# ScalarE and VectorE take x1 of group one between the two halves of the first w1

## The chip, the cores and the metric

The kernel runs on one core of a Trainium2 chip. The metric is the device time of one execution in microseconds (us). The core has five engines that run side by side and meet through semaphores: TensorE (PE; its weight loads are listed as PEld), VectorE (DVE), ScalarE (ACT), GpSimd (POOL) and SyncE (SP), which issues nearly all of the DMA transfers. The inputs are fixed by the reference's seed; all is float32.

## The reference

x is 8 batches of 128 rows of 512. Four layers are applied, each added to its input:

```python
x = x + (x @ W0.T + bias0 + lora0)      # lora0: rank 16, adapter picked per batch
x = x + einsum('bsi,boi->bso', x, w1[id1[b]])   # a 512x512 weight picked per batch
x = x * (1 + sigmoid(conv(mean of x over the first length[b] features)))
x = x + (x @ W3.T + bias3 + scale * lora3)      # lora3: rank 16, adapter and scale picked per batch
```

## The kernel before, in words

**Split operands.** A matmul takes fp32r operands. For precision each operand is split into hi (a rounded copy, made by ScalarE) and lo (the remainder, made by VectorE as full minus hi), and TensorE does three products: hi*hi, lo*hi, hi*lo. "raise" names ScalarE's half of a split and "lower" VectorE's. Before the split GpSimd adds the identity to each weight, so that `x + x @ W` is one product.

**Layer 0** works on two groups of four batches. Its result x1 is kept transposed: features on partitions, four column blocks (oc = 0 to 3) of 128 features, each in a PSUM bank of its own. For a group TensorE does the products of W0, the low-rank part down (`low_rank0`, line 577), and the low-rank part up (`add_low_rank0`, line 587), which closes the four banks one by one and raises `l0_done`. ScalarE then reads a bank with the bias into x1T_hi (line 336), VectorE into x1T_lo (line 445).

The banks are eight, and `bank[0]` is used twice: for column 0 of the first group ("group one" below and in the title) and for column 3 of the second. So TensorE's `layer0_column(3)` (lines 565 to 567, three matmuls for each of four chunks) waits for the first x1T_lo of the first group (`x1T_lo_ready` 1).

**Layer 1** takes w1 of one batch, loaded in two halves of 512 KB. For each half GpSimd adds the identity (line 249), ScalarE raises (`raise_w1`, line 305), VectorE lowers (`lower_w1`, line 408, the line of all of VectorE's subtractions), and TensorE (lines 603, 604, 608) multiplies. The w1 of batch 0 has tiles of its own (w_raw, w_hi, w_lo in the profile's names). That of batch 1 lies in the tiles of x of the first group, so the profile calls it x_raw, x_hi, x_lo; batch 2 in those of the second group, batch 3 in those of W0. Layer 1 of batch 0 waits for all four x1T_lo and for both halves.

**Layers 2 and 3.** The result of layer 1 goes to SBUF (x2, line 346), is transposed by TensorE (line 618), split (x2T, lines 352 and 408), summed under the mask (line 459), convolved over the features (line 628); layer 3 has lines 640, 641, 648 for W3, and the low-rank part in lines 663 (down; its result is split into h_cat) and 651 (up).

**Order.** Each engine runs one list of instructions in the order in which its function writes them; nothing reorders them. TensorE's order around the change is: layer 0 of the first group, column 0 of the second, low rank of the first, column 1, `add_low_rank0(0)`, columns 2 and 3, low rank of the second, layer 1 of batch 0, `add_low_rank0(1)`, layer 1 of batch 1, and then layer 3 of batch b and layer 1 of batch b + 2 in turn. GpSimd adds the identity to w1 of batch 0, to the four chunks of W3 and to w1 of batch 1, then makes the first a3 split (a_scaled, a_cat), and goes on with w1 of batch 2. The load of w1 of batch 1 waits for the split of the fifth adapter of layer 0; that of batch 3 waits for all eight (`b0_lo_ready` 8).

Of the kernel before, what the change touches and what calls it, by code (L numbers as in the profile page):

```python
# [24 lines left out]
def layers_kernel(nc, xT, len_dram, id0, id1, id3, w0T, bias0, ab0, w1T, conv_w, w3T, bias3, ab3, out):  # L25
# [3 lines left out]
    with ctx:  # L29
# [92 lines left out]
        def half_of(w, half):  # L122
            return w[:, 2 * half:2 * half + 2, :]
# [154 lines left out]
        def _(act):  # L278
# [14 lines left out]
            def raise_w3(c):  # L293
                act.wait_ge(w3_plus_i, c + 1)
                nc.scalar.copy(w3_hi[:, c, :], w3_raw[:, c, :]).then_inc(w3_hi_ready, 1)

            def raise_w1(b, half):
                act.wait_ge(w1_plus_i, 2 * b + half + 1)
                if b == 1:
                    act.wait_ge(low0_done, 1)  # L300
                if b in (2, 3):
                    act.wait_ge(low0_done, 2)
                if b >= 4:
                    act.wait_ge(l1_done, b - 3)
                nc.scalar.copy(half_of(w1_hi[b % 4], half), half_of(w1_raw[b % 4], half)).then_inc(w1_hi_ready, 1)  # L305
# [14 lines left out]
            def raise_h0(g):  # L320
                act.wait_ge(low0_done, g + 1)
                if g == 1:
                    act.wait_ge(l0_done, C)
                nc.scalar.copy(h0_cat[0:2 * G, :], ps_low[0:2 * G, :]).then_inc(h0_hi_ready, 1)
# [7 lines left out]
            def raise_x1T(g, oc):  # L332
                act.wait_ge(l0_done, C * g + oc + 1)
                if g == 0 and oc == 0:
                    act.wait_ge(bias0_loaded, DMA)
                nc.scalar.activation(x1T_hi[g][:, oc, :], ps_l0[g][oc][:, :], ACT.Identity,
                                     bias=bias0_cols[:, oc:oc + 1]).then_inc(x1T_hi_ready, 1)
# [36 lines left out]
                raise_a0(b)  # L374
                raise_b0(b)
            raise_h0(0)
            for half in range(2):
                raise_w1(0, half)
            for oc in range(C):
                raise_x1T(0, oc)  # L380
            for c in range(C):
                raise_w3(c)
            raise_h0(1)
# [22 lines left out]
        def _(dve):  # L406
            def subtract(out_, full, hi):
                return nc.vector.tensor_tensor(out_, full, hi.bitcast(F32), ALU.subtract)  # L408
# [10 lines left out]
            def lower_b0(b):  # L419
                dve.wait_ge(b0_hi_ready, b + 1)  # L420
                subtract(b0_cat[0:G, b, :], ab0_raw[b][0:G, B_COLS], b0_cat[0:G, b, :]).then_inc(b0_lo_ready, 1)
# [9 lines left out]
            def lower_w1(b, half):  # L431
                dve.wait_ge(w1_hi_ready, 2 * b + half + 1)
                subtract(half_of(w1_lo[b % 4], half), half_of(w1_raw[b % 4], half), half_of(w1_hi[b % 4], half)).then_inc(w1_lo_ready, 1)

            def lower_h0(g):
                dve.wait_ge(h0_hi_ready, g + 1)
                subtract(h0_cat[2 * G:LOW, :], ps_low[G:2 * G, :], h0_cat[G:2 * G, :]).then_inc(h0_lo_ready, 1)
# [5 lines left out]
            def lower_x1T(g, oc):  # L443
                dve.wait_ge(x1T_hi_ready, C * g + oc + 1)
                nc.vector.scalar_tensor_tensor(out=x1T_lo[g][:, oc, :], in0=ps_l0[g][oc][:, :], scalar=bias0_cols[:, oc:oc + 1],  # L445
                                               in1=x1T_hi[g][:, oc, :].bitcast(F32), op0=ALU.add, op1=ALU.subtract).then_inc(x1T_lo_ready, 1)
# [59 lines left out]
            for b in range(GROUP + 1, B):  # L506
                lower_a0(b)
            lower_h0(0)
            for half in range(2):
                lower_w1(0, half)  # L510
            for oc in range(C):
                lower_x1T(0, oc)
            for b in range(GROUP + 1, B):
                lower_b0(b)
            for c in range(C):
# [223 lines left out]
```

## Time and profile before

| | before |
|---|---|
| median of 3 runs | 98.95 us (98.65 to 98.96) |
| profiled execution, its own time | 99.07 us |
| its span in the profile | 97.5 us |
| PE busy | 90.7 us (93%) |
| DVE busy | 68.2 us (70%) |
| ACT busy | 54.4 us (56%) |
| POOL busy | 52.4 us (54%) |
| granted TensorE clock | full speed (2.4 GHz) over the whole span |
| DMA | 19.78 MB, mean 203 GB/s |

Busy shares are means over the whole span. They say which engine is close to being the bound, but what a change is worth is read at its place: who waits there, for whom, and what the waiting engine does next. The chain that ended last gives 64% of the span to PE and 17% to DMA, the latter at the start.

### The profile page before, as it was taken

How to read it: one execution, taken by the hardware profiler on the slowest of the kernel's cores; microseconds unless marked ns; L12 is line 12 of the kernel's file. 1: busy time of each engine (PE TensorE's matmuls, PEld its weight loads, DVE VectorE, ACT ScalarE, POOL GpSimd, SP SyncE). 2: the span in 40 equal slices, each digit the busy share in tenths (PEclk: the TensorE clock that was granted, in tenths of full speed). 3: DMA queues.
4: the chain of work that ended last, by engine and by line, in shares of the span. 5: the costliest groups of instructions: out<-in, count | busy, mean ns of one | idle time of the engine just before them, and what ended most of it. 6: DMA issues, size and time to landing. Idle time of an engine off the chain costs nothing.

```text
span 97.5 us, 1676 instructions
## 1 busy us (share of the span) xinstructions
PE 90.7 (93%) x514; PEld 74.6 (77%) x514; DVE 68.2 (70%) x116; ACT 54.4 (56%) x100; POOL 52.4 (54%) x66
## 2 busy tenths in 40 slices
PE   3989999999994999999999999999999999999960
PEld 3756888888982898988788888888888888888830
DVE  2042779999339999999997876886877867714530
ACT  2345449995449809996565457448448447235200
POOL 5840220000267599989999695693892921915000
PEclk9999999999999999999999999999999999999999
DMA  1899998897999998973127949648551060110203
GB/s 34 236 296 262 333 398 314 264 291 237 303 206 347 420 388 276 306 298 94 37 86 170 350 175 284 254 143 289 235 177 54 6 219 4 58 56 0 88 19 108
DMA packets 8942, 19.78 MB, mean 203 GB/s; under 512 B 998, under 2 KB 2278, under 8 KB 8934
## 3 DMA queue, kind: packets, MB, share of 16 engines
q1 hardware_dynamic: 8688, 19.54, 60.1%
q0 software_dynamic: 96, 0.01, 1.0%
q10 hardware_dynamic: 150, 0.13, 0.4%
q8 instruction: 4, 0.07, 0.3%
q14 instruction: 4, 0.03, 0.1%
HBM read 17.58 MB, written 2.10 MB: 202 GB/s over the span
## 4 chain that ended last, share of the span: by engine, by line
PE 64%; DMA 17%; SPq 6%; DVE 3%; ACT 2%; issue 2%; POOL 2%; DVEq 1%
DMA w_raw<-w0T_dram 9%; PE bank L640 9%; PE bank L603 8%; DMA w_raw<-w1T_dram 8%; PE bank L648 8%; PE bank L641 8%; PE bank L604 8%; PE bank L608 7%; PE bank L663 4%; PE bank L618 4%; PE bank L651 2%; PE bank L577 2%; PE bank L587 2%; SPq L157 2%; SPq L144 1%
## 5 line engine op out<-in xcount | busy, mean ns | idle before, releaser
L408 DVE TENSOR_TENSOR x_lo<-x_raw,x_hi 128x512 fp32r<-128x512 f32 (+1 forms) x16 | 15.9, 1016 | 9.2 <-ACT x_hi L287 8.0
L243 POOL TENSOR_TENSOR b_cat<-ab_raw,b_cat 32x512 fp32r<-32x512 f32 x8 | 13.9, 1741 | 13.3 <-ACT b_cat L318 13.3
L408 DVE TENSOR_TENSOR w_lo<-w_raw,w_hi 128x512 fp32r<-128x512 f32 (+1 forms) x16 | 15.9, 1004 | 4.8 <-ACT w_hi L305 4.8
L249 POOL TENSOR_TENSOR w_raw<-w_raw,identity_halo 128x256 f32<-128x256 f32 x8 | 6.2, 781 | 14.0 <-DMA w_raw<-w1T_dram 14.0
L640 PE MATMUL bank<-w_hi,x2T_hi 128*128 128x512 f32 x32 | 13.6, 426 | 0.0
L641 PE MATMUL bank<-w_lo,x2T_hi 128*128 128x512 f32 x32 | 12.6, 393 | 0.0
L305 ACT CAST w_hi<-w_raw 128x1024 fp32r<-128x1024 f32 x8 | 8.4, 1048 | 3.8 <-POOL w_raw L249 3.8
L249 POOL TENSOR_TENSOR x_raw<-x_raw,identity_halo 128x256 f32<-128x256 f32 x8 | 9.0, 1136 | 1.5 <-DMA x_raw<-w1T_dram 1.5
L352 ACT CAST x2T_hi<-bank 128x512 fp32r<-128x512 f32 x8 | 4.7, 587 | 8.8 <-PE bank L618 8.8
L648 PE MATMUL bank<-w_hi,x2T_lo 128*128 128x512 f32 x32 | 8.8, 396 | 0.0
L222 POOL TENSOR_TENSOR w_raw<-w_raw,identity_halo 128x128 f32<-128x128 f32 x8 | 5.0, 635 | 6.4 <-DMA w_raw<-w0T_dram 6.0
L305 ACT CAST x_hi<-x_raw 128x1024 fp32r<-128x1024 f32 x8 | 8.4, 1050 | 0.1
L358 ACT ACTIVATE gate<-bank,inv_length 128x1 f32<-128x1 f32 x8 | 2.1, 262 | 10.6 <-PE bank L628 10.6
L459 DVE SCALAR_TENSOR_TENSOR masked<-position,length,w_raw 128x512 f32<-128x512 f32 x8 | 6.6, 827 | 1.9 <-ACT w_raw L346 1.9
L408 DVE TENSOR_TENSOR x2T_lo<-bank,x2T_hi 128x512 fp32r<-128x512 f32 x8 | 5.5, 689 | 3.3 <-ACT x2T_hi L352 3.3
L565 PE MATMUL bank<-x_hi,w_hi 128*128 128x512 f32 x16 | 6.5, 405 | 1.2 <-DVE x1T_lo L445 1.2
L474 DVE SCALAR_TENSOR_TENSOR w_raw<-bank,gate_plus,bias_rows 128x512 f32<-128x512 f32 (+1 forms) x9 | 6.1, 689 | 1.8 <-PE bank L651 1.6
L648 PEld LDWEIGHTS bank<-w_hi,x2T_lo 128*128 128x128 f32 x32 | 5.9, 188 | 1.3
L603 PE MATMUL bank<-x_hi,x1T_hi 128*128 128x512 f32 x16 | 6.7, 420 | 0.0
L603 PE MATMUL bank<-w_hi,x1T_hi 128*128 128x512 f32 x16 | 6.7, 416 | 0.0
L641 PEld LDWEIGHTS bank<-w_lo,x2T_hi 128*128 128x128 f32 x32 | 6.1, 190 | 0.7
L640 PEld LDWEIGHTS bank<-w_hi,x2T_hi 128*128 128x128 f32 x32 | 6.0, 189 | 0.7
(84 smaller groups left out, 225.3 us busy)
## 6 DMA issues: line engine op xcount, KB each, us to landing
w_raw<-w1T_dram SPq DMA_DIRECT2D x8, 512.0 KB, 5.8
x_raw<-w1T_dram SPq DMA_DIRECT2D x8, 512.0 KB, 6.0
ab_raw<-ab_dram SPq DMA_DIRECT2D x8, 288.5 KB, 4.6
out_dram<-w_raw SPq DMA_DIRECT2D x7, 256.0 KB, 2.1
w_raw<-ab_dram SPq DMA_DIRECT2D x6, 288.0 KB, 5.4
x_raw<-xT_dram SPq DMA_DIRECT2D x5, 256.0 KB, 8.9
w_raw<-w0T_dram SPq DMA_DIRECT2D x4, 256.0 KB, 6.0
w_raw<-w3T_dram SPq DMA_DIRECT2D x4, 256.0 KB, 5.9
```

Source lines behind the costliest of these rows:

```text
L243: nc.gpsimd.tensor_tensor(b_lo, ab3_raw[0:G, b % 2, B_COLS], b_lo.bitcast(F32), ALU.subtract).then_inc(b3_lo_ready, 1)
L249: nc.gpsimd.tensor_tensor(d, d, identity.unsqueeze(1).broadcast_to([P, 2, P]), ALU.add).then_inc(w1_plus_i, 1)
L305: nc.scalar.copy(half_of(w1_hi[b % 4], half), half_of(w1_raw[b % 4], half)).then_inc(w1_hi_ready, 1)
L408: return nc.vector.tensor_tensor(out_, full, hi.bitcast(F32), ALU.subtract)
L459: nc.vector.scalar_tensor_tensor(out=masked[:, :], in0=position[:, :], scalar=length[:, b:b + 1], in1=x2[b % 2], op0=ALU.is_lt, op1=ALU.mu ...
L565: nc.tensor.matmul(ps, w0_hi[:, c, rows], x_hi[1][:, c, :], start=(c == 0), stop=False)
L603: nc.tensor.matmul(ps, hi[:, c, rows], w1_hi[b % 4][:, c, :], start=(c == 0), stop=False)
L604: nc.tensor.matmul(ps, hi[:, c, rows], w1_lo[b % 4][:, c, :], start=False, stop=False)
L608: last = nc.tensor.matmul(ps, lo[:, c, rows], w1_hi[b % 4][:, c, :], start=False, stop=(c == C - 1))
L640: nc.tensor.matmul(ps, hi[:, tokens(c)], w3_hi[:, c, :], start=(c == 0), stop=False)
L641: nc.tensor.matmul(ps, hi[:, tokens(c)], w3_lo[:, c, :], start=False, stop=False)
L648: nc.tensor.matmul(ps, lo[:, tokens(c)], w3_hi[:, c, :], start=False, stop=False)
```

## The change

In ScalarE's list and in VectorE's, the four instructions of x1T of the first group now stand between the first and the second half of w1 of batch 0; before, they stood behind both halves. No other engine's list is touched, and no wait is added or removed.

```diff
--- before.py
+++ after.py
@@ -374,10 +374,10 @@
                 raise_a0(b)
                 raise_b0(b)
             raise_h0(0)
-            for half in range(2):
-                raise_w1(0, half)
+            raise_w1(0, 0)
             for oc in range(C):
                 raise_x1T(0, oc)
+            raise_w1(0, 1)
             for c in range(C):
                 raise_w3(c)
             raise_h0(1)
@@ -506,10 +506,10 @@
             for b in range(GROUP + 1, B):
                 lower_a0(b)
             lower_h0(0)
-            for half in range(2):
-                lower_w1(0, half)
+            lower_w1(0, 0)
             for oc in range(C):
                 lower_x1T(0, oc)
+            lower_w1(0, 1)
             for b in range(GROUP + 1, B):
                 lower_b0(b)
             for c in range(C):
```

ScalarE's list at this place, before and then after. w1_hi is the raised half of w1 of batch 0, x1T_hi_0 the raised x1 of the first group, read out of banks 0 to 3; b0_cat and h0_cat belong to the low-rank part of layer 0.

```order
L312 CAST b0_cat<-w0_raw 96x512
L324 CAST h0_cat<-bank_6 64x512
L305 CAST w1_hi<-w1_raw 128x1024 x2
L336 ACTIVATE x1T_hi_0<-bank_0,bias0_cols 128x512
L336 ACTIVATE x1T_hi_0<-bank_1,bias0_cols 128x512
L336 ACTIVATE x1T_hi_0<-bank_2,bias0_cols 128x512
L336 ACTIVATE x1T_hi_0<-bank_3,bias0_cols 128x512
```

```order
L312 CAST b0_cat<-w0_raw 96x512
L324 CAST h0_cat<-bank_6 64x512
L305 CAST w1_hi<-w1_raw 128x1024
L336 ACTIVATE x1T_hi_0<-bank_0,bias0_cols 128x512
L336 ACTIVATE x1T_hi_0<-bank_1,bias0_cols 128x512
L336 ACTIVATE x1T_hi_0<-bank_2,bias0_cols 128x512
L336 ACTIVATE x1T_hi_0<-bank_3,bias0_cols 128x512
L305 CAST w1_hi<-w1_raw 128x1024
```

The second copy of w1_hi has moved from ahead of the four x1T_hi to behind them.

VectorE's list at this place, before and then after. Behind the moved part stand the lower halves of the last three adapters of layer 0 (b0_cat), of W3 (w3_lo), of the second group's low-rank product (h0_cat) and of w1 of batch 1 (x_lo_0).

```order
L408 TENSOR_TENSOR w1_lo<-w1_raw,w1_hi 128x1024 x2
L445 SCALAR_TENSOR_TENSOR x1T_lo_0<-bank_0,bias0_cols,x1T_hi_0 128x512
L445 SCALAR_TENSOR_TENSOR x1T_lo_0<-bank_1,bias0_cols,x1T_hi_0 128x512
L445 SCALAR_TENSOR_TENSOR x1T_lo_0<-bank_2,bias0_cols,x1T_hi_0 128x512
L445 SCALAR_TENSOR_TENSOR x1T_lo_0<-bank_3,bias0_cols,x1T_hi_0 128x512
L408 TENSOR_TENSOR b0_cat<-w0_raw,b0_cat 32x512 x3
L408 TENSOR_TENSOR w3_lo<-w3_raw,w3_hi 128x512 x4
L408 TENSOR_TENSOR h0_cat<-bank_6,h0_cat 32x512
L408 TENSOR_TENSOR x_lo_0<-x_raw_0,x_hi_0 128x1024 x2
```

```order
L408 TENSOR_TENSOR w1_lo<-w1_raw,w1_hi 128x1024
L445 SCALAR_TENSOR_TENSOR x1T_lo_0<-bank_0,bias0_cols,x1T_hi_0 128x512
L445 SCALAR_TENSOR_TENSOR x1T_lo_0<-bank_1,bias0_cols,x1T_hi_0 128x512
L445 SCALAR_TENSOR_TENSOR x1T_lo_0<-bank_2,bias0_cols,x1T_hi_0 128x512
L445 SCALAR_TENSOR_TENSOR x1T_lo_0<-bank_3,bias0_cols,x1T_hi_0 128x512
L408 TENSOR_TENSOR w1_lo<-w1_raw,w1_hi 128x1024
L408 TENSOR_TENSOR b0_cat<-w0_raw,b0_cat 32x512 x3
L408 TENSOR_TENSOR w3_lo<-w3_raw,w3_hi 128x512 x4
L408 TENSOR_TENSOR h0_cat<-bank_6,h0_cat 32x512
L408 TENSOR_TENSOR x_lo_0<-x_raw_0,x_hi_0 128x1024 x2
```

The second w1_lo has moved in the same way; what stands behind it keeps its order.

## Rows read from the trace of the kernel before

**Rows 1.** Waits, 24 to 56 us: us in total, times, longest us.

```profile
PE bank L565 <- DVE x1T_lo L445: 1.2, 1, 1.2
```

**Rows 2.** Chain that ended last, in order of time: start us, us, what.

```profile
47.70 0.31 PE bank L651
...
93.83 0.25 PE bank L651
```

**Rows 3.** Stretches: each engine's busy us, granted clock, DMA share, GB/s.

```profile
45.00:50.00 5.00, 5.00 (x31) 4.00 (x30) 4.91 (x8) 3.28 (x7) 4.84 (x5) 1.00 0.20 62
```

**Rows 4.** Timeline of TensorE: start us, us, operation [idle before it].

```profile
25.42 1.90 PE L587 MATMUL bank<-h_cat,b_cat 96*128 96x128 f32 x16
...
29.75 0.39 PE L567 MATMUL bank<-x_hi,w_lo 128*128 128x512 f32 x1
31.39 0.50 PE L565 MATMUL bank<-x_hi,w_hi 128*128 128x512 f32 x1 [1.25 <-DVE x1T_lo L445]
31.73 0.40 PE L566 MATMUL bank<-x_lo,w_hi 128*128 128x512 f32 x1
...
36.18 0.45 PE L603 MATMUL bank<-w_hi,x1T_hi 128*128 128x512 f32 x1
...
42.17 0.60 PE L618 MATMUL bank<-identity_halo,w_raw 128*128 128x128 f32 x4
...
45.15 0.22 PE L663 MATMUL bank<-x2T_hi,a_cat 128*64 128x128 f32 x1
...
47.54 0.47 PE L651 MATMUL bank<-b_cat,h_cat 96*128 96x512 f32 x1
```

**Rows 5.** Timeline of ScalarE.

```profile
25.41 1.05 ACT L305 CAST w_hi<-w_raw 128x1024 fp32r<-128x1024 f32 x1 [2.02 <-POOL w_raw L249]
28.25 1.05 ACT L305 CAST w_hi<-w_raw 128x1024 fp32r<-128x1024 f32 x1 [1.79 <-POOL w_raw L249]
29.20 2.41 ACT L336 ACTIVATE x1T_hi<-bank,bias_cols 128x512 fp32r<-128x512 f32 x4
36.38 0.58 ACT L324 CAST h_cat<-bank 64x512 fp32r<-64x512 f32 x1 [2.70 <-PE bank L577]
36.86 1.05 ACT L305 CAST x_hi<-x_raw 128x1024 fp32r<-128x1024 f32 x1
```

**Rows 6.** Timeline of VectorE.

```profile
29.33 1.22 DVE L408 TENSOR_TENSOR w_lo<-w_raw,w_hi 128x1024 fp32r<-128x1024 f32 x1 [1.61 <-ACT w_hi L305]
30.58 2.73 DVE L445 SCALAR_TENSOR_TENSOR x1T_lo<-bank,bias_cols,x1T_hi 128x512 fp32r<-128x512 f32 x4
33.23 1.87 DVE L408 TENSOR_TENSOR b_cat<-w_raw,b_cat 32x512 fp32r<-32x512 f32 x3
35.03 2.48 DVE L408 TENSOR_TENSOR w_lo<-w_raw,w_hi 128x512 fp32r<-128x512 f32 x4
37.54 0.69 DVE L408 TENSOR_TENSOR h_cat<-bank,h_cat 32x512 fp32r<-32x512 f32 x1
38.26 1.23 DVE L408 TENSOR_TENSOR x_lo<-x_raw,x_hi 128x1024 fp32r<-128x1024 f32 x1
39.40 1.42 DVE L408 TENSOR_TENSOR x_lo<-x_raw,x_hi 128x1024 fp32r<-128x1024 f32 x1
40.85 0.75 DVE L445 SCALAR_TENSOR_TENSOR x1T_lo<-bank,bias_cols,x1T_hi 128x512 fp32r<-128x512 f32 x1
...
44.17 0.68 DVE L408 TENSOR_TENSOR x2T_lo<-bank,x2T_hi 128x512 fp32r<-128x512 f32 x1
...
47.11 0.28 DVE L408 TENSOR_TENSOR h_cat<-bank,h_cat 32x128 fp32r<-32x128 f32 x1
```

**Rows 7.** Timeline of GpSimd.

```profile
32.10 0.64 POOL L249 TENSOR_TENSOR x_raw<-x_raw,identity_halo 128x256 f32<-128x256 f32 x1 [0.92 <-DMA x_raw<-w1T_dram]
33.34 4.68 POOL L249 TENSOR_TENSOR x_raw<-x_raw,identity_halo 128x256 f32<-128x256 f32 x1 [0.60 <-DMA x_raw<-w1T_dram]
...
38.34 1.39 POOL L236 TENSOR_TENSOR a_cat<-a_scaled,zero 128x128 fp32r<-128x128 f32 x1
```

## The prediction

> **What bounds the kernel now.** I read the time first. The profiled execution took 99.07 us with a span of 97.5 us, so 1.57 us lie around the span; the median of the three timed runs is 98.95, 0.12 less. Then the waits between 24 and 56 us, where the moved instructions stand. TensorE has one wait worth a change: the third column of group one, line 565, waits for VectorE's first x1T_lo [rows 1]. In the order of time, the chain of waits comes to this place through the load of w1 and through GpSimd, ScalarE and VectorE, and from the end of that wait to its last matmul, at 93.83 us, it stays on TensorE [rows 2]. So a microsecond taken from that wait counts in full, as long as no other operand comes late. The stretches say who could be late: from 45 to 50 us VectorE is busy 4.91 of 5.00 [rows 3], and from 29.33 its instructions follow one another [rows 6]. TensorE is the bound, VectorE runs close behind it, and that decides how much of the gain survives.
>
> **The wait that goes.** Now ScalarE copies the first half of w1 (batch 0) at 25.41 to 26.46, waits for GpSimd, copies the second half at 28.25 to 29.30, and only then turns to x1T [rows 5]. VectorE follows: the second w1_lo at 29.33 for 1.22, the first x1T_lo at 30.58, done about 31.33 (0.75, as the later one [rows 6]). TensorE's last matmul of column two starts at 29.75 and the next would start 0.23 later, at 29.98; it starts at 31.39, and the one after it 0.34 later instead of 0.23 [rows 4]. The wait costs 1.41 + 0.11 = 1.52 us.
>
> After the change x1T_hi comes right behind the copy that ends at 26.46. Its input is there: the sixteen matmuls of line 587 start at 25.42 and take 1.90 in all, so the first four, which are column 0, end at about 26.0 [rows 4]. Four x1T_hi take 2.41 [rows 5], one about 0.6 us, so the first is ready at about 27.05. VectorE's w1_lo of the first half runs 26.49 to 27.71, and its first x1T_lo 27.74 to 28.49. TensorE needs it at 29.98. It is there 1.5 us early, so the whole 1.52 goes. What the change delays is the second half of w1: ScalarE copies it at about 28.75 to 29.8 (GpSimd had it ready before 28.25), VectorE splits it after the four x1T_lo, at 30.4 to 31.64. TensorE wants it in layer 1 of batch 0, whose first matmul is now at 36.18 [rows 4] and then at about 34.7. It is covered by three microseconds. The change adds no instruction and no DMA; SyncE's and GpSimd's orders are as before. The load of w1 for batch 3 waits for b0_lo 8 and so is issued some 1.6 us earlier, behind the loads needed first: I cost it at nothing.
>
> **What is late next.** VectorE's block of w1_lo and four x1T_lo began at 29.33 and the b_cat behind it at 33.23, 3.90 later [rows 6]. After the change the same work begins at 27.74, b_cat at 31.64: VectorE is 1.59 ahead. The four w3_lo then end at 37.51 - 1.59 = 35.92 (35.03 + 2.48 before). Their inputs don't hold them: ScalarE turns to W3 at about 29.8, and VectorE gets there at 33.4.
>
> The next piece is w1 of batch 1, and it goes through GpSimd. Its first half was added at 32.10 in 0.64 while VectorE did x1T_lo, which reads PSUM and one SBUF tile. Its second half started at 33.34 and took 4.68, while VectorE did b_cat and w3_lo, which read two SBUF tiles each; it ended at 38.02, 0.51 after the last w3_lo, while VectorE was in h_cat, again from PSUM [rows 6, 7]. I read this as: the add doesn't get through while VectorE streams two SBUF tiles, and h_cat doesn't hold it. With VectorE 1.59 ahead, 32.10 no longer lies in x1T_lo but in b_cat (31.64 on). So now the first half is held too: until 35.92 + 0.51 = 36.43, instead of 32.74. ScalarE is free for it after h_cat (36.38 and 0.58 before, 1.52 earlier now: 35.44) but must wait, and copies at 36.46 to 37.51 instead of 36.86 to 37.91. VectorE's x_lo of this half starts at 37.54 instead of 38.26: its lead shrinks from 1.59 to 0.72. The second half is added behind the first, 0.63 later, when VectorE has only h_cat or nothing: 37.06; ScalarE copies it at 37.41 to 38.46 and VectorE goes straight on. Its second x_lo took 1.42 beside GpSimd, 0.20 over the plain 1.22 [rows 6], so between 0 and 0.1 of lead may come back: I take 0.75.
>
> The Trainium skill, page "SBUF — State Buffer", section "Who interferes with whom", states that a VectorE instruction with two SBUF inputs contends with a GpSimd instruction that reads SBUF, and one with at most one SBUF input does not. By that rule the add at 32.10 moves from an open stretch into a closed one, and the trace agrees (0.64 against 4.68). Without such a hold the sum would be 1.52, not 0.75. The same section has the pair held for the whole instruction; read by the letter, GpSimd would get in at the next boundary between two instructions, and that is the second case below.
>
> **Where TensorE then meets VectorE.** Each operand against its matmul, with TensorE 1.52 ahead and VectorE 0.75 ahead:
> - Layer 1 of batch 1 needs its second w1_lo for the two matmuls ahead of the transposes, 0.23 apart: 42.17 - 0.46 - 1.52 = 40.19 [rows 4]; it is done at about 40.1. No wait.
> - The transposes at 42.17 need the first x1T_lo of group two: 40.85 + 0.75 - 0.75 = 40.85 [rows 6] against 40.65. The lead falls to about 1.3.
> - The low-rank matmuls at 45.15 need x2T_lo: 44.17 + 0.68 - 0.75 = 44.10 against 43.85. The lead falls to about 1.05.
> - Line 651 at 47.54 needs h3_lo: 47.11 + 0.28 = 47.39 before, 0.15 ahead of it; and its step in the chain was 0.31 where the last one's is 0.25 [rows 2], so its weights were already just in time or 0.06 late. Here TensorE's lead can't exceed VectorE's: 0.75.
> - From 50 us on VectorE waits for others in each batch, and TensorE sets the pace to the end. The tail behind 93.83 is unchanged.
>
> The sum: 99.07 - 0.75 = 98.3 for a profiled execution, 98.2 on the scale of the median. Bounds: VectorE keeps all of its lead and TensorE gains 1.52 (97.4); or its lead is used up before 47.39 and TensorE gains 0 (98.95). I take the value between because the rows with the same instructions side by side (4.68, 0.51) give it.
>
> **Rivals.**
> *GpSimd gets in earlier.* The add of the first half slips in at a boundary between two b_cat or w3_lo. For it: a_cat on GpSimd started at 38.34 and ended at 39.73, at the boundary between the two x_lo (38.26 + 1.23 = 39.49), and the second x_lo grew by 0.20 [rows 6, 7]. Against it: the add of 33.34 passed six boundaries without getting in. Then two adds cost VectorE 0.2 each, its lead is 1.59 - 0.4 = 1.2, and line 651 follows: 98.95 - 1.2 = 97.75.
>
> *VectorE's lead is lost whole.* If h_cat holds GpSimd too, the first add ends 0.51 behind h_cat (36.64), at 37.15, ScalarE copies to 38.23 and x_lo starts at 38.26, exactly as before: no gain, 98.95. Against it stands the 38.02, inside h_cat.
>
> *Slower.* One mechanism, at the x_lo of batch 1 near 38.3. As in the case before x_lo can't start ahead of 38.26; GpSimd, which has done both adds by 37.8, starts its a_cat at about 38.2, just ahead of x_lo instead of just behind it, and holds VectorE for the 0.2 by which x_lo grew on such a meeting, twice (a_hi and a_lo): 0.4 us, and line 651 passes it on in full, 99.35. It decides from x_lo starting after 38.4. For it: GpSimd's short operations stand exactly there. Against it: it needs the case above first.
>
> *It doesn't do what it says.* If the first half of w1 landed 1.5 us later, x1T_lo would again miss 29.98. Nothing in the order of the loads moves before 30 us, so I give this little.
>
> **Chances.** Forecast (gain 0.4 to 1.0) 0.60, GpSimd in earlier (1.0 to 1.52) 0.20, lead lost 0.10, slower 0.06, not as it says or a gain of about 0.35 0.04. What this measurement can tell from no change is about 0.3%, 0.3 us. Faster by more: 0.60 + 0.20 + 0.03 = 0.83; within it 0.10; slower 0.07. The range takes both upper cases and the bottom of the forecast with the spread of the runs shown (0.3 us): 97.45 to 98.7.
>
> **What would show it.** Right: no wait of line 565 for x1T_lo, column three at 29.98; the first x1T_lo near 27.74; the add of x_raw at 32.10 now about 4.3 long and ending near 36.4; ScalarE waiting for GpSimd before its copy to x_hi; VectorE idle for about 0.9 before x_lo at 37.5; short TensorE waits at lines 618, 663 and 651; layer 3 from 50 us on about 0.75 earlier. Wrong: if the add of 32.10 ends before 35 us the gain is near 1.2 or above; if x_lo starts at 38.26 or later, or GpSimd's a_cat runs ahead of it, the gain is nothing or less; and if line 651 doesn't wait though VectorE's lead is under 1 us, my reading of that point is wrong.

## The result: slower by 1.8%

The changed kernel took 100.42 us (median of 6 runs, 100.25 to 100.95) where the kernel before took 98.80 in the same session (6 runs, 97.95 to 99.17): ratio 1.0183, 95% interval 1.0134 to 1.0232, clearly above 1. The forecast was 98.2 with 97.45 to 98.7 and a chance of 0.83 of faster: the sign was wrong, and the time lies far outside the range. The profiled execution took 100.66 us with a span of 99.1.

The ratios leave out executions of a kernel that lie more than 1.5% above its fastest, and here much of the spread comes from what this document is about, so each verdict also gives the median of all runs. Over the four later sessions the kernel before ran from 97.41 to 101.27 with medians of 98.90, 98.47, 98.86 and 98.76. The changed kernel ran in the first session (1.62 above the kernel before at the median) and in the second (0.98 above); a version measured in another session is compared with it over the kernel before of its own session.

TensorE's timeline of the changed kernel (start us, us, operation), from the warm-ups on:

```profile
6.24 2.08 PE L549 MATMUL bank<-x_hi,w_hi 128*128 128x512 f32 x4
8.12 1.91 PE L552 MATMUL bank<-x_lo,w_hi 128*128 128x512 f32 x4
9.82 1.52 PE L555 MATMUL bank<-x_hi,w_lo 128*128 128x512 f32 x4
11.19 1.07 PE L549 MATMUL bank<-x_hi,w_hi 128*128 128x512 f32 x4
...
26.80 1.90 PE L587 MATMUL bank<-h_cat,b_cat 96*128 96x128 f32 x16
...
31.36 0.39 PE L565 MATMUL bank<-x_hi,w_hi 128*128 128x512 f32 x1
...
39.21 2.00 PE L587 MATMUL bank<-h_cat,b_cat 96*128 96x128 f32 x16 [0.25 <-DVE h_cat L408]
...
42.51 0.60 PE L618 MATMUL bank<-identity_halo,w_raw 128*128 128x128 f32 x4
...
46.77 0.25 PE L663 MATMUL bank<-x2T_hi,a_cat 128*64 128x128 f32 x1 [1.02 <-issue]
...
49.17 0.44 PE L651 MATMUL bank<-b_cat,h_cat 96*128 96x512 f32 x1
```

Against [rows 4]: the wait of column three is gone, but the column begins at 31.36 where it began at 31.39. TensorE came 1.38 us later to line 587 (26.80 for 25.42), which ate what the wait gave back; the cause is in the first rows, where eight matmuls of layer 0 take 1.9 to 2.1 us for four instead of 1.07. The transposes of line 618 are 0.34 late, line 663 is 1.62 late (46.77 for 45.15), line 651 is 1.63 late (49.17 for 47.54), and the end is 1.6 late. So nearly all of the loss arises between 42.5 and 46.8 us, at a wait of 1.02 at line 663, which the trace puts down to no engine, and at the 0.3 for which the weight load of line 628 waits for the masked sum. VectorE's timeline says what it was:

```profile
28.12 0.75 DVE L445 SCALAR_TENSOR_TENSOR x1T_lo<-bank,bias_cols,x1T_hi 128x512 fp32r<-128x512 f32 x1 [1.13 <-ACT x1T_hi L336]
...
30.79 1.53 DVE L408 TENSOR_TENSOR w_lo<-w_raw,w_hi 128x1024 fp32r<-128x1024 f32 x1
32.24 1.12 DVE L408 TENSOR_TENSOR b_cat<-w_raw,b_cat 32x512 fp32r<-32x512 f32 x1
...
36.72 1.12 DVE L408 TENSOR_TENSOR w_lo<-w_raw,w_hi 128x512 fp32r<-128x512 f32 x1
37.76 0.67 DVE L408 TENSOR_TENSOR w_lo<-w_raw,w_hi 128x512 fp32r<-128x512 f32 x1
38.47 0.69 DVE L408 TENSOR_TENSOR h_cat<-bank,h_cat 32x512 fp32r<-32x512 f32 x1
...
42.91 1.83 DVE L459 SCALAR_TENSOR_TENSOR masked<-position,length,w_raw 128x512 f32<-128x512 f32 x1
...
45.99 0.68 DVE L408 TENSOR_TENSOR x2T_lo<-bank,x2T_hi 128x512 fp32r<-128x512 f32 x1
```

And GpSimd's, beside it:

```profile
30.60 0.64 POOL L249 TENSOR_TENSOR x_raw<-x_raw,identity_halo 128x256 f32<-128x256 f32 x1 [0.85 <-DMA x_raw<-w1T_dram]
31.88 0.94 POOL L249 TENSOR_TENSOR x_raw<-x_raw,identity_halo 128x256 f32<-128x256 f32 x1 [0.64 <-DMA x_raw<-w1T_dram]
32.78 0.74 POOL L230 TENSOR_TENSOR a_scaled<-ab_raw 128x64 f32<-128x64 f32 x1
33.60 0.73 POOL L236 TENSOR_TENSOR a_cat<-a_scaled,zero 128x128 fp32r<-128x128 f32 x1
34.41 0.79 POOL L238 TENSOR_TENSOR a_cat<-a_scaled,a_cat 128x128 fp32r<-128x128 f32 x1
35.16 1.08 POOL L249 TENSOR_TENSOR x_raw<-x_raw,identity_halo 128x256 f32<-128x256 f32 x1
...
42.90 1.29 POOL L243 TENSOR_TENSOR b_cat<-ab_raw,b_cat 32x512 fp32r<-32x512 f32 x1 [5.61 <-ACT b_cat L318]
```

In [rows 6, 7] the second add of w1 of batch 1 took 4.68 and VectorE's seven subtractions took 4.28 (33.23 to 37.51). Now the same add takes 0.94, GpSimd goes on to five more operations by 37.3, and the same seven subtractions take 6.19 (32.24 to 38.43): subtractions of 1.12 for 0.67, each beside a GpSimd operation. VectorE began these seven, called the run below, 1 us earlier than before and ended it 0.92 later. Then GpSimd, idle for 5.61 us, starts its b_cat at 42.90, and VectorE's masked sum, due at 42.91, takes 1.83 for 0.74 (its like in the profile of the kernel with GpSimd held, below). x2T_lo ends at 46.67 instead of 44.85, and line 663, which needs it, starts at 46.77.

### The profile page after: what moved, and what is told of

Its sections match the earlier page's. It is cut to its first block, busy times and chain, and to the rows that moved or that the text cites. A ratio compares the mean times of both kernels' runs of the same rounds, so it can differ in the third digit from the quotient of the medians.

```text
span 99.1 us, 1676 instructions
## 1 busy us (share of the span) xinstructions
PE 92.8 (94%) x514; PEld 76.0 (77%) x514; DVE 70.6 (71%) x116; ACT 54.3 (55%) x100; POOL 48.4 (49%) x66
## 4 chain that ended last, share of the span: by engine, by line
PE 77%; DVE 11%; DMA 4%; ACT 2%; issue 2%; DVEq 1%; POOL 0%; POOLq 0%
PE bank L640 9%; PE bank L648 7%; PE bank L641 7%; PE bank L603 7%; PE bank L604 7%; PE bank L608 6%; DVE w_lo L408 5%; PE bank L549 5%; PE bank L552 4%; PE bank L663 4%; PE bank L555 4%; DMA w_raw<-w0T_dram 4%; PE bank L618 4%; DVE x1T_lo L445 3%; DVE b_cat L408 3%; PE bank L587 2%
## 5 line engine op out<-in xcount | busy, mean ns | idle before, releaser
L408 DVE TENSOR_TENSOR x_lo<-x_raw,x_hi 128x512 fp32r<-128x512 f32 (+1 forms) x16 | 15.3, 974 | 8.6 <-ACT x_hi L287 7.5
L408 DVE TENSOR_TENSOR w_lo<-w_raw,w_hi 128x512 fp32r<-128x512 f32 (+1 forms) x16 | 17.2, 1088 | 2.2 <-ACT w_hi L305 2.2
L249 POOL TENSOR_TENSOR w_raw<-w_raw,identity_halo 128x256 f32<-128x256 f32 x8 | 5.4, 685 | 13.0 <-DMA w_raw<-w1T_dram 13.0
L459 DVE SCALAR_TENSOR_TENSOR masked<-position,length,w_raw 128x512 f32<-128x512 f32 x8 | 7.7, 963 | 2.0 <-ACT w_raw L346 2.0
L249 POOL TENSOR_TENSOR x_raw<-x_raw,identity_halo 128x256 f32<-128x256 f32 x8 | 6.2, 781 | 1.5 <-DMA x_raw<-w1T_dram 1.5
L230 POOL TENSOR_TENSOR a_scaled<-ab_raw 128x64 f32<-128x64 f32 x8 | 6.6, 829 | 0.0
```

The source lines that it names most:

```text
L230: nc.gpsimd.tensor_tensor(a_scaled[:, :, :], a_in, ab3_raw[:, b % 2, C * R + D:].unsqueeze(2).broadcast_to([P, C, R]), ALU.mult).then_inc( ...
L249: nc.gpsimd.tensor_tensor(d, d, identity.unsqueeze(1).broadcast_to([P, 2, P]), ALU.add).then_inc(w1_plus_i, 1)
L459: nc.vector.scalar_tensor_tensor(out=masked[:, :], in0=position[:, :], scalar=length[:, b:b + 1], in1=x2[b % 2], op0=ALU.is_lt, op1=ALU.mu ...
```

## The experiments

Four kinds of theory were tried. *Clock*: TensorE's late full speed is the loss. *Ports*: GpSimd's operations between VectorE's subtractions are the loss. *Landing*: there was mostly no wait to win. *Entry*: what decides whether GpSimd gets in.

**What repeats.** Both kernels once more, unchanged, and both with one edit:

```diff
-WARM_UPS = 10
+WARM_UPS = 14
```

after_again, the changed kernel. 

> The changed kernel once more, unchanged, to see what repeats. Two causes are in its first profile: TensorE ran its first 12 to 14 layer-0 matmuls at half pace (0.42 us apart instead of 0.23, 1.38 us late into column 0 of group two), and VectorE lost its lead between 30 and 46 us to GpSimd, whose operations stood beside its own (three w3_lo of about 1.1 us instead of 0.6, masked 1.83 instead of 0.74). Theory A (clock): the late rise of the clock is a draw of each execution; then this profile may show the early rise, with line 587 at 25.4 and a span near 97.3, and the single times spread over more than 1 us (97.5 to 100.5). Theory B (order of GpSimd and VectorE): the times repeat at 100.3 to 100.9 whatever the clock does, and masked is again about 1.8 us with a TensorE wait of more than 1 us at line 663.

Measured: median 99.88 (6 runs, 98.20 to 101.46), ratio 1.0107 (0.9962 to 1.0252). Its seven subtractions take 6.23, masked 1.83, the wait at line 663 is 1.01: theory B in the profile, though the times spread as A says, and the interval no longer excludes 1.

before_again, the kernel before. 

> The kernel before once more, unchanged. Theory A: of its executions some rise late too, so that the times spread from 98 to 100, and a late profile has line 587 at 26.8 instead of 25.4. Theory B: the times stay within 97.9 to 99.2 and the add of x_raw is again near 4.7 us.

Measured: median 98.54 (12 runs, 97.51 to 100.28), ratio 1.0033 (0.9973 to 1.0093): the times spread as A says, and the add is held as B says. Its profile has a span of 96.0, no wait of TensorE at all between 20 and 56 us, and this (GpSimd, then VectorE):

```profile
24.30 0.64 POOL L249 TENSOR_TENSOR w_raw<-w_raw,identity_halo 128x256 f32<-128x256 f32 x1 [12.75 <-DMA w_raw<-w1T_dram]
25.66 0.64 POOL L249 TENSOR_TENSOR w_raw<-w_raw,identity_halo 128x256 f32<-128x256 f32 x1 [0.71 <-DMA w_raw<-w1T_dram]
...
31.59 4.60 POOL L249 TENSOR_TENSOR x_raw<-x_raw,identity_halo 128x256 f32<-128x256 f32 x1 [0.63 <-DMA x_raw<-w1T_dram]
```

```profile
26.07 2.67 DVE L408 TENSOR_TENSOR w_lo<-w_raw,w_hi 128x1024 fp32r<-128x1024 f32 x2 [1.84 <-ACT w_hi L305]
28.76 0.75 DVE L445 SCALAR_TENSOR_TENSOR x1T_lo<-bank,bias_cols,x1T_hi 128x512 fp32r<-128x512 f32 x1
```

This is what the second profile found: the second half of w1 is added 1.36 us behind the first, both w1_lo follow one another without a gap, and x1T_lo is done at 29.51, before TensorE asks. In the profile that the forecast rests on the two adds stood 2.61 apart (24.74 and 27.35). In the seventeen other profiles of this study they stand 1.19 to 2.12 apart; of the kernels with the old order only one of these (2.11 apart) has any wait at line 565, 0.5 us on its weight load. In four of the six other profiles of the old order TensorE also came to line 587 0.7 to 1.8 us later than 25.42, which hides such a wait too; before_again (25.54) is the clean one. The wait that the change removes was mostly not there.

after_w14, the changed kernel. 

> The changed kernel with 14 instead of 10 warm-up matmuls ahead of layer 0 (they last till about 7.9 us at half pace, 1.7 us into the time of chunk 0, which has slack before chunk 1's operands arrive near 9.6). If the clock then rises before layer 0, line 587 comes at about 25.4 to 25.8. Theory A: the span falls to about 97.5 to 98, near the kernel before. Theory B: line 587 comes earlier but the wait at line 663 grows by as much, and the time stays at 100.2 or above.

before_w14, the kernel before. 

> The kernel before with 14 instead of 10 warm-up matmuls, the partner of the run above. Both theories: 98.5 to 99.3, since four more warm-ups cost little of the path (chunk 1 waits for its operands until about 9.6 us). Theory A: it equals after_w14 within 0.3 us or is 1 us slower than it. Theory B: after_w14 is 1 to 2 us slower than this.

Measured: 99.40 (12 runs, 98.04 to 101.47), ratio 1.0044 (0.9983 to 1.0105), and 98.28 (14 runs, 97.46 to 100.75), ratio 1.0000 (0.9952 to 1.0047). The medians are 1.1 apart, as theory B expected. In the profile of the changed kernel layer 0 runs at full pace and line 587 comes at 25.38; the wait at 663 is still 1.01, and the span 97.3 against 99.1. The profiled execution of its partner took 100.44: the seven subtractions take 5.89, masked 1.84, line 663 waits 1.00. So the kernel before has this loss too, now and then, and the clock is a part of the excess (about 0.5 us between medians of 99.88 and 99.40, well inside the spread), not all of it.

**Taking GpSimd out of the way.** One line in GpSimd's list:

```diff
+            pool.wait_ge(w3_lo_ready, C)
             add_identity_w1(1)
             split_a3(0)
```

after_pool_waits. 

> The changed kernel, with one wait added: GpSimd begins its adds of w1 of batch 1 only when VectorE has done all four w3_lo. So GpSimd can't run beside VectorE's b_cat and w3_lo. Theory ports (VectorE's b_cat and w3_lo take turns with GpSimd's operations and lose about 2 us, which the kernel before mostly escapes because its add is held out): VectorE's seven subtractions are again 0.60 us apart, h_cat at about 36.0, no 1.8 us masked, no wait at line 663; the time is 98.0 to 98.6, 1.5 to 2 us under the changed kernel in the same session. Theory clock (the late rise of TensorE's clock is what costs): the time stays where the changed kernel's is, 99.9 or more, since the wait doesn't touch the first 12 us.

before_pool_waits. 

> The kernel before with the same added wait, the partner of the run above: it makes certain what its fast executions do by themselves. Theory ports: no execution near 100.5 is left, median 98.3 to 98.9 (add of w1 of batch 1 ends later than in the first profile, at about 38.8), and the changed kernel with the wait is 0.5 to 1.0 us faster than this one: the gain that was predicted. Theory clock: the spread of 97.4 to 100.7 stays, and the two kernels with the wait differ as the two without it.

Measured: 98.92 (6 runs, 98.54 to 99.15), ratio 1.0130 (1.0097 to 1.0163), and 98.79 (6 runs, 98.37 to 99.24), ratio 1.0128 (1.0090 to 1.0167); the two kernels are equal. The first is 0.45 above the kernel before of its session at the median, where the changed kernel was 0.98 and 1.62 above. Its profiled execution took 98.98 against 100.66, though its layer 0 ran at half pace (2.07, 1.91 and 1.54 for four matmuls) and line 587 came at 26.80, both as in the changed kernel's first profile. VectorE's subtractions are 0.60 apart again, and no matmul waits from 20 to 56 us (weight loads do, for 0.4 and 0.2). The wait has a price of its own: both kernels are 1.3% above the best executions of the kernel before, and in the profile the adds start only at 36.30 and VectorE idles 0.56 ahead of x_lo. Ports over clock; but the second half of the expectation, a gain of 0.5 to 1.0 between the two, failed.

The same two with 14 warm-ups, to have the clock out as well. after_w14_pool_waits: 

> The changed kernel with 14 warm-ups (clock at full rate before layer 0) and GpSimd waiting for the four w3_lo before its adds of w1 of batch 1 (no meeting with VectorE's subtractions). Both disturbances found so far are then out. Theory old (the forecast: 1.5 us of wait at line 565 go, 0.75 stays as gain): this is 0.5 to 1.0 us faster than its partner below. Theory landing (the wait at line 565 was there only because the second half of w1 landed 2.6 us behind the first in that one execution; mostly it lands 1.2 to 1.4 behind, and then there is neither a wait nor idle time of VectorE to win): the two are equal within 0.3 us. Both: no execution above 99, median 97.3 to 98.2.

before_w14_pool_waits: 

> The kernel before with the same two edits, the partner of the run above. Theory old: 0.5 to 1.0 us slower than it, with a wait of TensorE at line 565. Theory landing: equal within 0.3 us, no such wait or one under 0.3 us, median 97.3 to 98.2.

Measured: 98.33 (12 runs, 97.66 to 98.96) and 98.89 (12 runs, 97.88 to 100.83), ratios to the kernel before 0.9980 (0.9935 to 1.0026) and 1.0014 (0.9953 to 1.0075). The profiles have neither a wait at 565 nor a difference: spans 97.0 and 96.8. The medians differ by 0.56 in favour of the change, but 98.40 and 98.63 of the profiled executions and the overlapping intervals don't settle that as a gain. Landing is borne out by the missing wait; equality within 0.3 isn't shown. One expectation failed that bears on the argument: none of these executions should have passed 99, yet in the old order five of twelve took 99.2 to 100.8 with GpSimd held out of the run. None of the five was profiled, so the kernel before has late executions with a cause that stays open, and its spread can't be put down to GpSimd alone.

**Fewer meetings.** The same wait one line lower, behind the two adds, so that at most two operations of GpSimd can meet the run:

```diff
             add_identity_w1(1)
+            pool.wait_ge(w3_lo_ready, C)
             split_a3(0)
```

With 14 warm-ups, after_w14_a3_waits: 

> The changed kernel with 14 warm-ups, and GpSimd waits for the four w3_lo behind its two adds of w1 of batch 1, ahead of the a3 split. At most two GpSimd operations, not seven, can then meet VectorE's b_cat and w3_lo. Theory ports (each GpSimd operation that gets between two subtractions costs VectorE 0.2 to 0.5 us): the span from the first b_cat to h_cat is 4.3 (nothing gets in) to 5.3 us (two get in), against 6.2 in the changed kernel; no masked of 1.8 us; median 97.3 to 98.5, about 1 us under the changed kernel with 14 warm-ups. Rival (what slows VectorE is its own late start, not GpSimd): the time stays at 99.4.

before_w14_a3_waits: 

> The kernel before with the same two edits. Theory ports: its rare slow executions (99.8 to 100.8 with 14 warm-ups) are gone and its median is 97.4 to 98.2; equal to its partner within 0.4 us. Rival: as the kernel before with 14 warm-ups, 97.5 to 100.8.

Measured: 98.07 (12 runs, 97.72 to 99.32), ratio 0.9949 (0.9913 to 0.9985), the only one of the seventeen ratios here whose interval lies below 1 (one of seventeen may do so by chance), and 98.24 (12 runs, 97.52 to 99.11), ratio 0.9997 (0.9943 to 1.0051). With 10 warm-ups, after_a3_waits: 

> The changed kernel with 10 warm-ups as given and GpSimd waiting for the four w3_lo behind its two adds of w1 of batch 1. With 14 warm-ups and this wait it was at 98.07. Theory ports alone: 98.1 to 98.9, so that nearly all of the excess of the changed kernel (100.4, 99.9) was GpSimd's seven operations. Rival clock: 99.2 or more, since TensorE's clock rises late in most executions with 10 warm-ups (1.4 us).

before_a3_waits: 

> The kernel before with 10 warm-ups and the same wait ahead of the a3 split. Theory ports: 97.5 to 99.1, its executions above 99.5 gone, within 0.4 us of its partner. Rival clock: the spread of 97.4 to 100.7 of the kernel before stays.

Measured: 98.37 (12 runs, 97.62 to 99.19), ratio 0.9973 (0.9922 to 1.0025), and 98.58 (12 runs, 97.61 to 99.52), ratio 0.9960 (0.9908 to 1.0013). With 10 warm-ups and this one line the changed kernel is 0.39 under the kernel before instead of 0.98 to 1.62 above it. Rival clock expected 99.2 or more. The second run tells nothing of late executions, since the kernel before itself stayed at 99.41 or less beside it. The profile of after_a3_waits shows the dose: two adds get in, and the seven subtractions take 5.19 (31.14 to 36.33), 0.9 over the free run, all of it in b_cat, where the adds are:

```profile
31.14 2.78 DVE L409 TENSOR_TENSOR b_cat<-w_raw,b_cat 32x512 fp32r<-32x512 f32 x3
33.85 2.48 DVE L409 TENSOR_TENSOR w_lo<-w_raw,w_hi 128x512 fp32r<-128x512 f32 x4
```

**The collision at 42.9 us.** after_sum_later:

```diff
-            sum_x2(0)
             for oc in range(2, C):
                 lower_x1T(1, oc)
+            sum_x2(0)
```

> The changed kernel with one VectorE instruction moved: the first masked sum (line 459, two tiles in SBUF) stands behind the last two x1T_lo instead of ahead of them, so that GpSimd's b_cat, which starts in the same hundredth of a microsecond, runs beside x1T_lo (PSUM). Theory ports: masked is 0.74 to 0.9 long instead of 1.83, x2T_lo comes about 1.0 us earlier, the wait at line 663 goes from 1.0 us to 0.3 or less, and the time falls by 0.7 to 1.1 us against the changed kernel. Rival (the lead was lost before 41 us, the collision only adds idle time that TensorE has anyway): the time changes by less than 0.3 us.

Measured: 99.64 (6 runs, 99.27 to 100.21), ratio 1.0219 (1.0179 to 1.0259). Line 663 no longer waits; line 628, which needs the sum, waits 0.46 instead. The time is 1.17 above the kernel before of its session, between the 0.98 and 1.62 of the changed kernel, so the expected gain of 0.7 to 1.1 isn't shown. In the profile masked was still 1.12 long, and the seven subtractions took 6.64: the collision stands in the traces, but its share of the time stays open.

**Moving less.** after_one lets only the first x1T pass, on both engines:

```diff
+            raise_x1T(0, 0)
+            raise_w1(0, 1)
-            for oc in range(C):
+            for oc in range(1, C):
                 raise_x1T(0, oc)
-            raise_w1(0, 1)
```

> Only the first of the four x1T stands between the two halves of w1, on ScalarE and on VectorE; the other three stay behind, as in the kernel before. TensorE's wait at line 565 needs only that first one. VectorE's b_cat then begins about 1 us later than in the changed kernel, so more of the adds of w1 of batch 1 meet x1T_lo (PSUM) as before. Theory ports: the line 565 wait is gone as in the changed kernel, and how the time comes out depends on whether GpSimd's second add is held out; 97.5 to 98.3 if it is held, 99 to 99.8 if it isn't. Theory clock: as the changed kernel, 99.9.

Measured: 99.15 (12 runs, 97.57 to 100.34), ratio 0.9998 (0.9946 to 1.0051). The profiled execution (98.47) had GpSimd's second add held for 4.77 us and a free run of 4.29. That x1T_lo stands there again takes the loss away in part of the executions; the wide spread fits both outcomes of the race, though only one was profiled.

**What decides who gets in.** Two kernels that move nothing but the meeting. after_gate is the changed kernel with GpSimd held until the second w1_lo is done:

```diff
+            pool.wait_ge(w1_lo_ready, 2)
             add_identity_w1(1)
             split_a3(0)
```

> The changed kernel with one wait: GpSimd begins its adds of w1 of batch 1 only when VectorE has done the second w1_lo (w1_lo_ready 2), which holds it by at most 0.9 us. Theory entry (GpSimd gets in at the end of the long 128x1024 subtraction that the change puts ahead of b_cat; if its add arrives within the run of 128x512 and 32x512 subtractions instead, it is held out to the end of the run): the add now arrives just behind the start of the first b_cat, takes 4 us or more, the seven subtractions stay 0.60 us apart (b_cat to h_cat 4.3 us instead of 6.2), masked 0.74, and the median falls from 100 to 98.2 to 98.9. Rival alternation (GpSimd and VectorE take turns whenever both have work; lock-outs were chance): VectorE's run is again near 6 us, masked 1.8, median 99.6 or more.

Measured: 98.29 (12 runs, 97.57 to 99.15), ratio 1.0027 (0.9978 to 1.0076). VectorE's timeline, then GpSimd's (the added line of code moves VectorE's line numbers up by one):

```profile
29.58 1.22 DVE L409 TENSOR_TENSOR w_lo<-w_raw,w_hi 128x1024 fp32r<-128x1024 f32 x1
30.71 1.88 DVE L409 TENSOR_TENSOR b_cat<-w_raw,b_cat 32x512 fp32r<-32x512 f32 x3
32.52 2.48 DVE L409 TENSOR_TENSOR w_lo<-w_raw,w_hi 128x512 fp32r<-128x512 f32 x4
...
40.67 0.74 DVE L460 SCALAR_TENSOR_TENSOR masked<-position,length,w_raw 128x512 f32<-128x512 f32 x1
```

```profile
30.87 5.22 POOL L249 TENSOR_TENSOR x_raw<-x_raw,identity_halo 128x256 f32<-128x256 f32 x2 [1.46 <-DVE w_lo L409]
```

The first add starts at 30.87, 0.16 behind the first b_cat, and is held to the end of the run, past six boundaries; the run takes 4.29, masked 0.74, and TensorE waits for nobody, although its first four matmuls of layer 0 were at half pace here too (2.07). A wait that holds GpSimd for at most 1.46 us puts the kernel 0.47 under the kernel before of its session instead of 0.98 to 1.62 above it, a difference of 1.5 to 2.1 us. Rival alternation expected 99.6 or more.

vector_only is the kernel before with VectorE's half of the change and not ScalarE's:

```diff
-            for half in range(2):
-                lower_w1(0, half)
+            lower_w1(0, 0)
             for oc in range(C):
                 lower_x1T(0, oc)
+            lower_w1(0, 1)
```

> Only VectorE's half of the change: its four x1T_lo stand between the two w1_lo, ScalarE's order is that of before. x1T_lo then can't start before ScalarE's second w1_hi and first x1T_hi, about 28.5 to 30, so the second w1_lo stands at about 31.3 to 32.5, under the arrival of GpSimd's second add (31.9). Theory entry: GpSimd gets in at its end, VectorE's b_cat to h_cat is 5.5 us or more and the median is 99.3 to 100.5, as slow as the whole change though nothing is gained at line 565. Rival (the loss comes from ScalarE's half, by the later second w1_hi): 98.5 to 99, as before.

Measured: 100.84 (6 runs, 100.39 to 101.44), ratio 1.0232 (1.0162 to 1.0302), as slow as the whole change, and 2.55 us above after_gate in the same session (VectorE first, then GpSimd):

```profile
31.86 1.21 DVE L408 TENSOR_TENSOR w_lo<-w_raw,w_hi 128x1024 fp32r<-128x1024 f32 x1
32.99 2.63 DVE L408 TENSOR_TENSOR b_cat<-w_raw,b_cat 32x512 fp32r<-32x512 f32 x3
35.55 3.64 DVE L408 TENSOR_TENSOR w_lo<-w_raw,w_hi 128x512 fp32r<-128x512 f32 x4
```

```profile
32.10 1.47 POOL L249 TENSOR_TENSOR x_raw<-x_raw,identity_halo 128x256 f32<-128x256 f32 x1 [0.58 <-DMA x_raw<-w1T_dram]
```

GpSimd's add arrives in the long subtraction, waits it out and finishes at 33.57, across the start of the first b_cat; from there the two alternate and the run takes 6.20. The rival, that ScalarE's half of the change brings the loss, fails.

Of the eighteen profiles, the four of the pool_waits kernels hold GpSimd out of the run altogether; the other fourteen sort without exception:

| at the start of VectorE's first b_cat | profiles | seven subtractions, us |
|---|---|---|
| one of GpSimd's adds is under way | 8: after, after_again, after_w14, after_sum_later, vector_only, before_w14, and after_a3_waits and before_a3_waits | 5.89 to 6.64 (5.03 and 5.19 where the wait stops GpSimd behind its adds) |
| none is; the next arrives within the run | 6: before, before_again, after_one, after_gate, and both a3 kernels with 14 warm-ups | 4.28 to 4.29 |

In the old order x1T_lo stands ahead of b_cat and the first add passes beside it in 0.64; it takes an arrival in the last 0.64 us to be under way at the start. In the new order a two-input subtraction of 1.22 us stands there, at about 30 to 32 us, where the adds mostly arrive (the first at 30.3 to 31.4 in eleven of the thirteen profiles where nothing holds it, the second 1.2 to 1.3 behind it), and an add that arrives in it is stretched to its end and beyond. Where nothing holds the adds, one is under way at the start in six of seven profiles with all four x1T_lo ahead of the second w1_lo, and in two of five of the old order.

Being under way at the start is what counts, not when a later add comes. In after_again the first add crosses the start of the run at 31.30. GpSimd then waits 0.49 for data, and the second add, begun at 32.37 inside the run, gets in behind one subtraction (0.67) and takes 1.18:

```profile
31.08 0.80 POOL L249 TENSOR_TENSOR x_raw<-x_raw,identity_halo 128x256 f32<-128x256 f32 x1 [0.88 <-DMA x_raw<-w1T_dram]
32.37 1.18 POOL L249 TENSOR_TENSOR x_raw<-x_raw,identity_halo 128x256 f32<-128x256 f32 x1 [0.49 <-DMA x_raw<-w1T_dram]
```

In after_gate an add begun inside the run, where none had crossed its start, is held past six.

## Why the prediction was wrong, point by point

**What bounds the kernel.** TensorE as the bound and VectorE close behind held. That the wait at line 565 is worth 1.52 us in the median was the first failure: the number was right for the one execution profiled and stands in no other. I named a later landing as a way in which the change might do nothing, but not that this execution was itself the late one: the gap of 2.61 us between the two adds was in the waits (GpSimd's second wait for w1), and I took it for the kernel's. The arrival of w1 of batch 1 at 32.10 was this execution's too: in the twelve other profiles in which nothing holds it, the first add starts at 30.32 to 31.96.

**The wait that goes.** It goes; in the first profile of the changed kernel the clock used the room: 1.38 us late at line 587. In this order ScalarE's x1T_hi also stands first in line behind line 587, so TensorE's late start reached VectorE, which it did not before. The waits between 24 and 58 us:

```profile
ACT x1T_hi L336 <- PE bank L587: 2.0, 2, 1.7
DVE x1T_lo L445 <- ACT x1T_hi L336: 1.1, 1, 1.1
```

I had asked only whether line 587 was done by 26.46, with its time from one execution.

**VectorE's lead: the step that failed with the sign.** I said that the add, falling into b_cat instead of x1T_lo, would be held to the end of the run, 36.43, at VectorE's full pace. Where it really fell into b_cat that is what happened: in after_gate it was held for as long, ScalarE waited, and VectorE idled 0.37 ahead of x_lo. But in the changed kernel the adds arrived at 30.6 and 31.9, in x1T_lo and in the long w1_lo that the change had put there. The second was under way at the first b_cat, and the two engines alternated: +1.9 us on seven subtractions. I had placed that long subtraction at 30.4 to 31.64 myself and checked no arrival against it but the one at 32.10.

**The rivals.** "GpSimd gets in earlier" had the right mechanism and the wrong price. I counted two adds at 0.2 and called it a gain of 1.2; once in, GpSimd brought everything it had, seven operations, and each subtraction beside one grew by up to 0.45. The slower rival had a collision of a GpSimd operation just ahead of a VectorE one, but at x_lo, for 0.4; it came at masked, for 1.1, because GpSimd had run out of work early and sat waiting for ScalarE. Its chance of 0.06 was far too small for a gain that hung on the order of arrival of two engines.

The rule cited from the Trainium skill ("SBUF — State Buffer", "Who interferes with whom") that an instruction with two SBUF inputs contends with a GpSimd instruction that reads SBUF is borne out: 0.64 for an add beside x1T_lo, up to 1.47 beside the long w_lo and up to 4.77 in the run. My reading of it, that GpSimd gets in at the next boundary, fits the eight alternating profiles and not the six in which an add passed several boundaries without getting in.

**Line 651 and the sum.** The limit that I saw there was never reached in a held execution of the changed kernel. In after_gate h_cat ends at 45.89 and the matmul of line 651 (652 in that file) starts at 46.09; in before_again, the kernel before with its add held and its loads close together, it starts at 46.09 too, and both spans are 96.0. Held against held, one profile of each, the change gains nothing: the 0.75 was a difference to one late execution. What is left is the price of GpSimd getting in, which the change brings more often; how much of the 1.62 of the first session was that and how much the late clock of its executions is not separated.

## What to carry to other kernels

A wait in one profile is a draw until a second execution shows it: compare the landing times behind it with another profile before it is counted as gain. When an instruction is moved on VectorE, list which of its neighbours read two SBUF tiles, and check every GpSimd operation that can arrive there, in its earliest and its latest case, not only the one in the trace. Here one semaphore wait that keeps GpSimd from starting across the beginning of a run of subtractions took the whole loss back (1.5 to 2.1 us), but left the kernel equal to the one before (1.0027). Where the wait stands matters: behind the second w1_lo or behind the two adds it cost nothing visible, behind all four w3_lo the kernels were 1.3% above the best executions of the kernel before. The least time of all, 0.5% under the kernel before with four more warm-ups (0.9949), wants a second measurement before it is called a gain.

## What the runs showed of the hardware

VectorE and GpSimd have two lasting ways of sharing. Held: a GpSimd add of 0.64 us takes up to 4.77 us, to the end of seven subtractions with next to no pause between them. Alternating: from the same instructions, each takes its turn and the run of 4.28 takes 5.89 to 6.64, or 5.03 and 5.19 where GpSimd has only two adds to bring. An add under way at the start of the run tips it (eight profiles of eight, against none of six without). Why a waiting add loses each of six boundaries in a row in the one case, and gets in at the next in the other even after a pause of 0.49, no run here shows; it stays open.

TensorE reached full pace at different times behind the same ten warm-up matmuls. In nine of the twelve profiles with ten, at least the first four matmuls of layer 0 took 2.07 us or more instead of 1.07 to 1.21, as at 1.2 instead of 2.4 GHz, and at worst this went on for about twelve matmuls, with line 587 1.4 us later than in the kernel before (after) and 1.8 later (before_a3_waits), though TensorE had been busy since 1.5 us in all of them; in the other three they didn't. In none of the six with fourteen did four matmuls take more than 1.34, but their layer 0 started at 6.7 to 7.6 us instead of 6.1 to 6.4. The stretches and the page show a granted clock of 1.00 from the start in both cases, so that only the matmuls' own pace tells it.
